# Two fused graph-attention layers: the order in which heads of both layers take their slots

### Which function is being tuned?

```python
h = relu(layernorm(x))
# layer 0, per graph, 4 heads of 64
sim  = where(adj, q @ k.T * 64**-0.5, -3.4e38)
x    = x + softmax(sim) @ v @ Wo + bo
h = relu(layernorm(x))
# layer 1, per graph, 8 heads of 32
m    = h @ map_w.T + map_b;  n = m / norm(m)
cos  = (n @ n.T) * ~adj
p    = softmax(where(adj, -1e10, q(m) @ k(m).T / sqrt(32))) * keep
a    = (cos > 0.1) * p
x    = x + relu((a @ gcn(h)) @ gcn_W.T / (a.sum(-1) + 1))
```

### Which lines change?

The second head of layer 0 (X1) is taken up one slot later, and the first of layer 1's middle units (Y1) one slot earlier. The pair is still scored together at the slot of X0. So units are no longer scored in the order of their numbers: `scored` counts the place of each unit in the order of scoring, and VectorE waits for that count. The ring's order follows from the same walk. Over a step of six slots the users of the ring were sY0, cY2', sX0, sX1, cY3', cY0, sY1, sY2, sY3, cY1 (s score, c cosine, ' of the step before), and are now sY0, cY2', sX0, sX1, cY3', sY1, cY0, sY2, cY1, sY3.

```diff
-PATTERN = (("Y", 0), ("X", 0), ("X", 1), ("Y", 1), ("Y", 2), ("Y", 3))
+PATTERN = (("Y", 0), ("X", 0), ("Y", 1), ("X", 1), ("Y", 2), ("Y", 3))
...
         self.score_ring, self.cos_ring, self.ring_users = {}, {}, []
+
+        self.scored = {}
         for a in range(total):
             u = self.unit_at[a]
             if u and not (u.kind == "X" and u.j == 1):
                 for v in self.scored_with(u):
+                    self.scored[v.n] = len(self.scored) + 1
                     self.score_ring[v.n] = len(self.ring_users)
                     self.ring_users.append(("score", v))
...
             def mask_and_max(u):
-                dve.wait_ge(scores_ready, u.n + 1)
+                dve.wait_ge(scores_ready, plan.scored[u.n])
                 if u.n >= PROB_RING:
                     dve.wait_ge(turned, u.n + 1 - PROB_RING)
```

### What does the profiler show before the change?

One profiled execution on the slowest core, in us unless ns is written; L12 is line 12 of the kernel. 1 busy time (PEld: TensorE's weight loads), 2 busy tenths in 40 slices (PEclk: granted clock), 3 DMA queues, 4 the chain that ended last, 5 costly groups with the idle time before them and its releaser, 6 DMA issues.

```text
span 1511.0 us, 42641 instructions
## 1 busy us (share of the span) xinstructions
PE 1453.5 (96%) x15148; PEld 1134.7 (75%) x15148; DVE 1079.9 (71%) x3417; ACT 1130.8 (75%) x2693; POOL 888.0 (59%) x1188
## 2 busy tenths in 40 slices
PE   6998999999999999999999999999999999998997
PEld 4666777787777777777777877778777777776775
DVE  5555767777677777767777777777767777776797
ACT  3545787877778787787878778787777878777687
POOL 3665756747476583756748476574847748463520
PEclk9999999999999999999999999999999999999999
DMA  4005232243213333232243323334232243313250
GB/s 140 29 2 222 101 127 99 113 154 123 117 57 126 141 127 137 104 126 85 113 154 127 118 70 133 126 118 154 98 127 72 113 154 127 127 59 124 86 228 26
DMA packets 88959, 173.17 MB, mean 115 GB/s; under 512 B 12464, under 2 KB 55984, under 8 KB 88752
## 3 DMA queue, kind: packets, MB, share of 16 engines
q1 hardware_dynamic: 88080, 168.36, 30.0%
q10 hardware_dynamic: 672, 2.10, 0.4%
HBM read 27.81 MB, written 8.39 MB: 24 GB/s over the span
## 4 chain that ended last, share of the span: by engine, by line
PE 57%; POOL 13%; issue 10%; SPq 7%; DVE 5%; ACT 5%; DMA 2%; ACTq 1%; POOLq 0%; DVEq 0%
PE turn L456 13%; PE work L476 12%; PE score L489 6%; PE work L527 6%; PE score L499 6%; PE work L533 5%; SPq L370 4%; PE score L494 4%; POOL parts L921 4%; PE work L611 3%; POOL inv_norm L949 3%; POOL parts L919 2%; PE work L456 2%; ACT prob L788 2%; DVE prob L654 2%
## 5 line engine op out<-in xcount | busy, mean ns | idle before, releaser
L654 DVE CUSTOM_DVE_ANT_0 prob<-score,mask_sb 128x512 f32<-128x512 f32 x768 | 523.0, 683 | 293.9 <-PE score L489 214.2
L797 ACT COPY prob_t<-turn 128x512 f32<-128x512 f32 x768 | 446.7, 583 | 239.7 <-PE turn L456 237.2
L788 ACT ACTIVATE prob<-prob,row_min 128x512 f32<-128x512 f32 x768 | 560.4, 730 | 84.8 <-DVE row_min L654 80.0
L456 PE MATMUL turn<-ident,prob 128*128 128x128 f32 x3072 | 464.3, 274 | 10.5 <-POOL prob L972 8.0
L456 PEld LDWEIGHTS turn<-ident,prob 128*128 128x128 f32 x3072 | 377.7, 141 | 108.5 <-issue 17.4
L666 DVE SCALAR_TENSOR_TENSOR prob<-score,prob 128x512 f32<-128x512 f32 x512 | 350.5, 686 | 6.8 <-ACT prob L788 4.1
L972 POOL TENSOR_SCALAR prob<-prob,sum 128x512 f32<-128x512 f32 x256 | 177.0, 693 | 233.7 <-DVE sum L662 225.3
L494 PE MATMUL score<-stacks 128*128 128x512 f32 x512 | 232.1, 454 | 3.4 <-DVE row_min L654 1.9
L499 PE MATMUL score<-stacks 128*128 128x512 f32 x512 | 227.5, 448 | 2.6 <-DVE row_min L654 1.4
L499 PEld LDWEIGHTS score<-stacks 128*128 128x128 f32 x512 | 96.4, 190 | 102.5 <-issue 85.6
L788 ACT ACTIVATION_READ_ACCUMULATOR prob<-prob,row_min 128x1 f32 x768 | 149.4, 194 | 0.0
(11 more groups left out here) (104 smaller groups left out, 1972.6 us busy)
## 6 DMA issues: line engine op xcount, KB each, us to landing
stacks<-parts SPq DMA_DIRECT2D x378, 256.0 KB, 2.5
stacks<-parts SPq DMA_DIRECT2D x252, 128.0 KB, 2.4
tok<-x_dram SPq DMA_DIRECT2D x16, 512.0 KB, 3.9
adj_raw<-adj_dram SPq DMA_DIRECT2D x32, 256.0 KB, 4.7
x_kept<-x_dram SPq DMA_DIRECT2D x16, 512.0 KB, 4.1
out_dram<-x_kept SPq DMA_DIRECT2D x16, 512.0 KB, 3.2
stacks<-parts ACTq DMA_DIRECT2D x6, 256.0 KB, 3.8
stacks<-parts ACTq DMA_DIRECT2D x4, 128.0 KB, 3.5
```

Of the source, the lines that this page charges most:

```text
L456: return nc.tensor.transpose(dst, src, ident[:, :])
L654: nc.vector.tensor_tensor_reduce(out=prob[:, r, :], in0=score_bank[plan.score_ring[u.n] % SCORE_BANKS][:, :], in1=(mask0, mask1)[layer][:, ...
L788: nc.scalar.activation(prob[:, r, :], prob[:, r, :], ACT.Exp, bias=row_min[:, r:r + 1], scale=-1.0, accum_out=total).then_inc(exped, 1)
L797: nc.scalar.copy(prob_t[:, u.n % TURN_RING].rearrange("p c q -> p (c q)"), turn_bank[u.n % 2][:, :]).then_inc(turn_copied, 1)
```

### How long did it take before?

| | |
|---|---|
| time, median of 3 runs | 1514.21 us (1509.56 to 1515.66) |
| profiled execution: time, span | 1512.8 us, 1511.0 us |
| TensorE matmul | 1453.5 us busy (96%), clock 0.994 of full |
| VectorE | 1079.9 us (71%) |
| ScalarE | 1130.8 us (75%) |
| GpSimd | 888.0 us (59%) |

### What was expected?

TensorE, 96% busy, was taken to bound the steady part. Bank waits of about 2.9 us per body in 14 bodies gave 41 us, trimmed to 39 for overlap: 1553 us, 8 in 10 between 1528 and 1578.

### Faster or slower?

The kernel now needs 3.9% more time.

| | before | after |
|---|---|---|
| time, median of 4 runs each | 1512.94 us | 1571.59 us (1567.58 to 1575.19) |
| ratio | | 1.0389, 95% interval 1.0373 to 1.0406 |
| profiled span | 1511.0 us | 1573.4 us, clock 0.994 |
| TensorE matmul busy | 1453.5 us (96%) | 1458.9 us (93%) |

The change makes the kernel 3.9% slower. The work is the same; TensorE's busy time grew by 5 us, the span by 62. First, the page's groups of the kernel after (busy, mean ns, idle before and what ended most of it): the score of layer 1 that answers to the earlier trace rows (L497 is the old L494), the transpositions and the cosines.

A forecast was written before the change was run, and what follows sets the result against it.

The forecast's parts named there:

- The likeliest case: Whole kernel: about 39 us slower, so 1553 us; chance of slower by over 0.5% was 0.86.
- No gain to be had: Layer 1's costliest score group: idle only 3.4 us, 1.9 for VectorE's mask-and-minimum, so nearly nothing can be won.
- The bank's release, step by step: Y2's score waits for the bank X1's later mask frees: about 1.2, 0.75, 1.0 us in fourth, sixth, eighth steps.
- In the other five steps ... hidden: Outside the fourth, sixth and eighth steps, fills of 1.4 us or more hide the two VectorE passes, costing nothing.
- TensorE has no slack to give it back: TensorE cannot recover the 41 us of bank waits; overlap with other waits trims the loss only to 39 us.
- The other side: Fills hide the passes everywhere and more even selects remove the few waits: 1511 us; chances within 0.5% 0.09, faster 0.05.

### Why was the prediction right, and what it missed?

**Direction and size.** 1553 us was forecast, within 1528 to 1578, slower at 0.86; 1571.6 was measured. The likeliest case was 39 us on top of the 1514; measured were 58.7 (1571.6 - 1512.9), or 60.0 against the 1511.6 us that the kernel before took beside the experiments. The main cause of the outcome is X1's later place in two engines' lists. On VectorE, X1's score bank, which Y2's score takes next, is freed two passes later: TensorE, busy 96% of the time before and without slack, waited 45.3 us for a bank in the whole span, against 1.9 before. On GpSimd, X1's norm pass comes late for TensorE's transposition: 16.2 us of such waits, against 8.0. With X1's mask and its GpSimd norm pass put back where they stood, and all else as changed, the kernel took 1529.0 us, so 42.6 of the 60.0 us lie in these two places together.

**No gain to be had: right.** The waits that a better order could remove were 1.9 us on layer 1's scores. The new order did not touch the largest other one (21.8 and 21.4 us for GpSimd's normalised tokens).

**The bank's release, step by step: right.** The forecast shifted X1's mask by two passes of 0.61 us and read off where TensorE would run into it: fourth step 1.2 us (measured 12.1 to 13.3, +1.2), sixth 0.75 (10.1 to 10.8, +0.7), eighth 1.0 by an estimate that rested on no row of the trace (10.8 to 12.0, +1.2). The waits themselves, one in each of these steps, are 1.27, 0.63 and 0.95 us, 2.85 a body where 2.9 was forecast. In the other five steps the fills were to hide it: of the 46 waits 42 lie in the three steps named; the other four are 2.3 us in the second step of the first of the 14 bodies, 1.0 us in the seventh of the last, and two of 0.3 us behind the last. A dose test bears the mechanism out where it is clean: with one of the two passes taken from ahead of X1's mask the fourth step took 12.7 us, half of the way back. The sixth and the eighth were back almost wholly (10.2 and 10.8 us): in the sixth the wait was about as long as one pass of 0.61 us, and in the eighth that test also took a third VectorE pass, which empties the bank of the output projection, from ahead of X1's mask, so there it does not tell the two passes from the emptying. With X1's mask wholly put back the fourth and the eighth step returned to 12.1 and 10.7 us, but the sixth stayed at 10.7, as another wait took the bank's place.

**"In the other five steps ... hidden": wrong in the fifth.** The forecast followed only VectorE's list. The same later slot moves X1 in GpSimd's list too, behind a pow (the inverting of layer 1's norms) of 2.93 us and a scaling of 1.05 us of the slot before. X1's transposition waits for it: the fifth step went from 10.9 to 12.0 us, 1.1 us in each of 14 bodies, 15 us. With only GpSimd's pass put back the kernel took 1555.4 us, 16.2 less. That is the missed term and most of the distance from 1553 to 1571.6. It stood in the trace of the kernel before, where X1's norm pass lay at 800.47 and the pow at 804.21. The Trainium skill states the rule beneath it, in "PSUM — Partial Sum Buffer", section "Engine vs sequencer instructions": the queues of ScalarE, VectorE and GpSimdE are strictly first in, first out. The trace agrees: the norm pass started at 843.70, 0.10 us after the scaling ahead of it had ended at 843.60, though its reciprocal had been made some 6 us before.

**A smaller term, the start.** At the fourth step of the first body that holds both layers the changed kernel is already 6.5 us behind (166.5 against 160.0 us), with 3.1 us of waiting for a stacked head where 0.8 was waited before, and 2.3 us for a bank where 1.1 was in its second step. The forecast priced all 14 bodies alike.

**"TensorE has no slack to give it back": right, but the waits overlap.** The forecast took off 2 us for waits that overlap with others. The overlap is larger: with X1's mask alone put back, the scores' waits for the bank fell from 45.3 to 3.4 us, and the kernel gained only 12.6 us (1559.0), as the transpositions' wait for GpSimd rose from 16.2 to 32.0. The bank's wait in the fourth step had been hiding part of GpSimd's lateness in the fifth. So no single share can be given to either: the mask is worth 12.6 us with GpSimd late and 26.4 with GpSimd on time, both below the forecast's 39; in the second case other waits in the fifth and sixth step took part of the bank's place. That the measured time still lay within the range is in part luck: the range reached 25 us above the forecast, and the term that it had not seen cost 16.

**What is left.** 17.4 us stay with both put back. A body of that kernel is 1.3 us longer than before (11 bodies take 1007.2 us, against 993.0), 18 us in 14: the second step +0.3, the fifth +0.4, the sixth +0.6. In the sixth TensorE waits 1.03 us for GpSimd's normalised tokens (0.79 before), in the fifth 0.24 us for GpSimd's scaling, and in the second 0.51 us for ScalarE's copy of v, the last two not waited before. This remainder goes with the parts not undone, VectorE's later reciprocal of X1 and TensorE's and ScalarE's order, but which of them makes it was not tried. Y1's first score also waits 3.0 us for its stacked head, where 0.8 was waited before, but at the next body that kernel is only 1.0 us behind (225.6 against 224.6 us), so the start has little part in it.

**The other side** was that fills hide the passes everywhere and the more even order of selects wins the few waits. The fills do hide them in five steps of eight, and there was no win: no step became shorter by more than its own scatter.

### What carries over to other kernels?

Where engines run fixed lists at fixed lags, one unit moved by one slot moves in every engine's list: go through each list, and look at what long instruction now lies between it and its user. For a ring of buffers, write down for each use the slot of the release it waits for, and count in time, not slots: here a lead of one slot that held only a transposition for the waiting engine did not cover two VectorE passes. Price such waits step by step, by shifting the passes in the timeline; but do not add waits on different engines, since lifting the first brings the second forward, and only both together show what the move costs.

### What did the runs show that was not expected?

Undoing less was faster than undoing more. With X1's mask behind Y1's but ahead of Y0's select the kernel took 1544.2 us, with it ahead of both 1559.0, since the second let TensorE run further into GpSimd's late norm pass: 24.4 us of such waits in the first, 32.0 in the second; its sixth step is longer as well, 10.7 against 10.2 us. With the mask ahead of both, the fifth step took one of two lengths, 13.0 or 14.6 us, from body to body; why it has two was not looked into.
